# Weight products of two cross-attentions dealt out over four slots, tables moved behind the moments, operands padded to 128 rows

**Trace summary.** The page is one execution under the profiler, slowest core; times in us unless marked ns, Lnnn a source line. Parts: engine busy times, 40 slices in busy tenths (PEclk is TensorE's granted clock), DMA queues, the critical chain, the costliest instruction groups (busy, mean ns, idle before and its releaser), DMA issues. The chain is left out here.

```text
span 3198.2 us, 72026 instructions
## 1 busy us (share of the span) xinstructions
PE 2829.3 (88%) x25704; PEld 2153.0 (67%) x25739; DVE 2268.1 (71%) x5486; ACT 1887.5 (59%) x3629; POOL 1714.2 (54%) x1824
## 2 busy tenths in 40 slices
PE   7969989798999885797687899899999799998998
PEld 5757775456888654575466555688888677776665
DVE  5567764665777641786786777677777688888787
ACT  3346763355666422464676565566666588886675
POOL 2122211223555456563874366688888589887800
PEclk9999999799999886899899899999999999999999
DMA  4010001000000345000000632000000000001000
GB/s 164 1 23 14 14 9 67 7 2 8 10 7 5 121 112 117 10 6 24 13 16 14 252 89 73 3 1 0 0 0 0 6 8 6 5 5 41 29 1 27
DMA packets 95168, 104.64 MB, mean 33 GB/s; under 512 B 40716, under 2 KB 82125, under 8 KB 91984
## 3 DMA queue, kind: packets, MB, share of 16 engines
q1 hardware_dynamic: 90328, 96.08, 9.7%
q0 software_dynamic: 4608, 5.57, 1.1%
HBM read 80.84 MB, written 13.71 MB: 30 GB/s over the span
## 5 line engine op out<-in xcount | busy, mean ns | idle before, releaser
L2232 PE MATMUL bank<-l3a_ln_xnT,far 128*128 128x128 f16 x3072 | 194.4, 220 | 1.8 <-POOL l3a_ln_xnT L2046 1.8
L2232 PEld LDWEIGHTS bank<-l3a_ln_xnT,far 128*128 128x128 f16 x3072 | 181.7, 99 | 3.3 <-POOL l3a_ln_xnT L2046 2.2
L877 PE MATMUL bank<-l2f_xnT,l2f_wi 128*128 128x512 f16 x672 | 156.5, 381 | 7.0 <-POOLq L741 6.4
L3553 PE MATMUL bank<-l0x_v,l0x_pT 128*128 128x128 f32 x1024 | 133.9, 279 | 4.1 <-ACT l0x_pT L3981 2.5
L3553 PEld LDWEIGHTS bank<-l0x_v,l0x_pT 128*128 128x128 f32 x1024 | 126.8, 191 | 14.9 <-issue 5.8
L1226 PE MATMUL bank<-l3f_xnT,near 128*128 128x512 f16 x480 | 120.6, 388 | 6.9 <-DVE l3f_xnT L1011 3.5
L3146 POOL TENSOR_TENSOR l1x_prob<-l1x_prob,l1x_srec 128x512 f32<-128x512 f32 x64 | 66.7, 1043 | 111.1 <-DVE l1x_srec L2911 111.1
L1241 PE MATMUL bank<-near,l3f_h 128*128 128x256 f16 x960 | 119.1, 274 | 5.1 <-DVE l3f_h L1016 2.2
L877 PEld LDWEIGHTS bank<-l2f_xnT,l2f_wi 128*128 128x128 f16 x672 | 65.3, 98 | 77.8 <-POOLq L741 9.9
L1241 PEld LDWEIGHTS bank<-near,l3f_h 128*128 128x128 f16 x960 | 93.9, 98 | 34.4 <-DVE l3f_h L1016 4.1
L3841 DVE TENSOR_REDUCE l0x_smax<-bank 128x4 f32<-128x512 f32 x128 | 86.3, 686 | 29.1 <-PE bank L3494 27.0
(11 more groups left out here) (740 smaller groups left out, 9402.0 us busy)
## 6 DMA issues: line engine op xcount, KB each, us to landing
far<-in_l1f_in SPq DMA_DIRECT2D x32, 256.0 KB, 4.4
l2f_front<-l2f_shares SPq DMA_DIRECT2D x5, 1024.0 KB
sums<-near SPq DMA_DIRECT2D x2, 2176.0 KB, 19.3
far<-in_l1f_down SPq DMA_DIRECT2D x32, 128.0 KB, 5.0
far<-sums SPq DMA_DIRECT2D x8, 512.0 KB, 7.3
l2f_wi<-in_l2f_in SPq DMA_DIRECT2D x14, 256.0 KB, 5.9
far<-l0x_kT SPq DMA_DIRECT2D x64, 48.0 KB
far<-l2x_kT SPq DMA_DIRECT2D x32, 96.0 KB
```

The source lines that it names most:

```text
L877: last = nc.tensor.matmul(bank[:, :], wi16[n % 2][p][:, a, k, :], xnT[q][:, k, 512 * g:512 * g + 512], start=(k + p + q == 0), stop=(k == ...
L2232: last = nc.tensor.matmul(bank[:, P * j:P * j + P], w(k, 512 * c + P * j, P, p), norm.xnT[u][q][:, k, :], start=(k + p + q == 0), stop=(k ...
L3553: last = nc.tensor.matmul(b_o[:, at:at + P], pT[f % 3][:, j, :], v_all[b % NV][:, hv:hv + P], start=True, stop=True)
```

**Starting point.**

- median of 3 runs: 3204.16 us (3202.68 to 3210.98)
- profiled execution, its own time: 3199.97 us
- span of its profile: 3198.2 us
- mean granted TensorE clock: 0.951
- busy: TensorE matmul, weight load: 2829.3 us (88%), 2153.0 us (67%)
- busy: VectorE, ScalarE, GpSimd: 2268.1 us (71%), 1887.5 us (59%), 1714.2 us (54%)
- one score by key of l2a (49 rows, 512 columns): 386 ns, 64 of them
- one mask product of l1x (1 row, 512 columns): 384 ns, 64 of them

**Computes.**

```
l1x  q = LN(x) Wq (16 heads of 128), k = ctx Wk, v = ctx Wv (8 heads, each shared by 2 query heads)
     y = softmax(q k^T * scale + mask) v ;  x += y Wo
l3x  the same with 16 key heads, no mask, and q and k divided by their root mean square
l2a  grouped causal self-attention: 16 query heads of 16, 4 key heads, normalised and rotated q and k
```

**Change tried.** The merges of the output weights leave slot 2 and go into slots 3 to 6, two in each, on two banks of their own (the heads' and the outputs', not used until slots 7 and 8). The tables are made in slot 0 behind the first moments. The mask's row and the row of ones get 127 rows of zeros. In l2a the score by key reads the block-diagonal copy of the keys and both halves of the queries, 128 rows; the copy takes one row more, and GpSimd clears one column of the queries in each block.

```diff
-    MERGES = 8 + 8 * merged
+    EARLY = 8 * merged
+    MERGES = EARLY + 8
+    def merges_at(b, c_):
+        if not isinstance(b, int):
+            return ()
+        f = NC * b + c_ - (NC - 2)
+        return range(EARLY) if f == 0 else range(EARLY + 2 * f - 2, EARLY + 2 * f) if 1 <= f <= 4 else ()
...
-        b_m = core.bank[1:4] + core.bank[7:8]
+        b_early, b_late = core.bank[1:4] + core.bank[7:8], core.bank[2:4]
+        b_m = lambda n: b_early[n % 4] if n < EARLY else b_late[n % 2]
...
-            one_row = sb("one_row", [1, P], BF16)
-            mrow_b = [sb(f"mrow_b{u}", [1, HC, P], BF16) for u in range(2)]
+            one_row = sb("one_row", [P, P], BF16)
+            mrow_b = [sb(f"mrow_b{u}", [P, HC, P], BF16) for u in range(2)]
...
-                def merge():
-                    for n in range(MERGES):
-                        if n >= len(b_m):
-                            pe.wait_ge(m_lo, n - len(b_m) + 1)
+                def merge(todo):
+                    for n in todo:
+                        since(pe, m_lo, n - 3 if n < EARLY else n - 1)
...
+                    merge(merges_at(b, c_))
                     if isinstance(b, int) and NC * b + c_ == NC - 2:
-                        merge()
+                        since(pe, m_lo, EARLY)
+                        pe.wait_ge(tables_done, 1)
+                    if isinstance(b, int) and NC * b + c_ == NC + 2:
+                        pe.wait_ge(m_lo, MERGES)
...
-                dve.wait_ge(tables_in, 32)
+                def tables_part():
+                    dve.wait_ge(tables_in, 32)
+                    if merged:
+                        nc.vector.memset(one_row[:, :], 0.0)
+                        for u in range(2):
+                            nc.vector.memset(mrow_b[u][:, :, :], 0.0)
+                        dve.drain()
+                        nc.vector.memset(one_row[0:1, :], 1.0)
...
                         if ln and c_ != 1:
                             start_norm(b, u, c_)
+                        if isinstance(b, int) and NC * b + c_ == 0:
+                            tables_part()
...
-                    if isinstance(b, int) and NC * b + c_ == NC - 2:
-                        merge()
+                    merge(merges_at(b, c_))
...
-                        after(sp, s_made, UB * R * (b - 1))
+                        after(sp, st_made if kind == "grouped" else s_made, UB * R * (b - 1))
-                            rows = slice(SLOT * r, SLOT * r + KS)
+                            rows = slice(SLOT * r, SLOT * r + (KX if kind == "grouped" else KS))
...
-                        rows = slice(SLOT * u, SLOT * u + KX)
-                        last = nc.tensor.matmul(bank[:, :], kT[b % NK][rows, g % R, :],
-                                                q2T[g % 2][rows, :, :].rearrange("p j q -> p (j q)"),
+                        last = nc.tensor.matmul(bank[:, :], diagonal[b % 2][:, g % R, u, :],
+                                                q2T[g % 2][:, :, :].rearrange("p j q -> p (j q)"),
...
+                    if kind == "grouped":
+                        nc.gpsimd.memset(z[:, :, KS:KX], 0.0)
```

More of the change, by code:

```diff
@@ L2723, in _ @@
                 pe.wait_ge(weights.arrived, 16 * len(weights.todo))
-                def merge():
-                    for n in range(MERGES):
-                        if n >= len(b_m):
-                            pe.wait_ge(m_lo, n - len(b_m) + 1)
+                def merge(todo):
+                    for n in todo:
+                        since(pe, m_lo, n - 3 if n < EARLY else n - 1)
                         for at, w, left, right in products(n):
-                            last = nc.tensor.matmul(b_m[n % len(b_m)][:, at:at + w], left, right, start=True,
-                                                    stop=True)
+                            last = nc.tensor.matmul(b_m(n)[:, at:at + w], left, right, start=True, stop=True)
                         last.then_inc(m_made, 1)
-                    pe.wait_ge(m_lo, MERGES)
-                    pe.wait_ge(tables_done, 1)
                 def turn_probs(it):
@@ L2882, in _, with merge @@
             def _(dve):
-                dve.wait_ge(tables_in, 32)
[L2884 to L2895, removed]
+                def tables_part():
[6 more added lines that the diff above has]
+                        nc.vector.memset(one_row[0:1, :], 1.0)
+                        nc.vector.tensor_scalar(mrow[:, :], mrow_u8[:, :], -1.0, -NEG, ALU.add, ALU.mult)
+                        nc.vector.tensor_copy(mcol[:, :], mcol_u8[:, :])
+                    else:
+                        nc.vector.tensor_tensor(gain[:, :], gains[:, 0:1], gains[:, 1:2], ALU.mult)
+                        nc.vector.memset(one_b[:, :], 1.0)
+                        nc.vector.memset(one_h[:, :], 1.0)
+                    dve.drain().then_inc(tables_done, 1)
+                def merge(todo):
+                    for n in todo:
                         dve.wait_ge(m_hi, n + 1)
-                        nc.vector.scalar_tensor_tensor(place(n, 1), b_m[n % len(b_m)][:, :], W_SCALE, place(n, 0),
+                        nc.vector.scalar_tensor_tensor(place(n, 1), b_m(n)[:, :], W_SCALE, place(n, 0),
                                                        ALU.mult, ALU.subtract).then_inc(m_lo, 1)
@@ L2976, in start_norm @@
                     if c_ == 2 and merged:
-                        nc.vector.tensor_copy(mrow_b[u][:, :, :], mrow[:, bass.ds(P * b, P)].unsqueeze(1)
+                        nc.vector.tensor_copy(mrow_b[u][0:1, :, :], mrow[:, bass.ds(P * b, P)].unsqueeze(1)
                                               .to_broadcast([1, HC, P]))
@@ L3031, in _, with merge @@
                 norm.prime_act(act)
-                def merge():
-                    for n in range(MERGES):
+                def merge(todo):
+                    for n in todo:
                         act.wait_ge(m_made, n + 1)
-                        nc.scalar.activation(place(n, 0), b_m[n % len(b_m)][:, :], ACT.Copy, scale=W_SCALE
+                        nc.scalar.activation(place(n, 0), b_m(n)[:, :], ACT.Copy, scale=W_SCALE
                                              ).then_inc(m_hi, 1)
```

**After the run.** The edit saved 0.97% of the run time.

The changed kernel took 3176.40 us (median of 4 runs, 3172.55 to 3178.78) beside 3207.48 us before (4 runs): a ratio of 0.9903, 95% interval 0.9884 to 0.9922, so about 1% or 31 us faster. In a second series on another occasion it was 3182.44 us beside 3205.00, ratio 0.9926 (0.9912 to 0.9939). The profiled execution took 3178.78 us; that of before, 3199.97 us, was the fastest of all executions of that kernel, so the two profiles lie only 21 us apart.

What follows compares the result with a forecast made beforehand. TensorE was taken to stand still for the weights' products at the starts of l1x and l3x: 7.4 + 9.8 + 1.2 + 1.5 = 19.9 us gross, 7 us coming back, net 13 us: 3191 us, range 3184 to 3201.

Steps and rivals of the forecast that it cites:

- The tables: Made behind the first moments: 1.2 us in l1x, 1.5 us in l3x, where the gains' DMA wait now covers the moments.
- shorter fills: Start of l1x and l3x: projections start at once, no longer behind weight products; 7.4 us and 9.8 us of TensorE wait.
- the padding of l1x's mask product: Padding as a whole should bring nothing: the 49-row product already takes 386 ns for 512 columns.
- "nothing": In l2a, padding the score by key brings nothing, as TensorE is 98% busy at a granted clock of 1.00.
- GpSimd's memsets: Price of l2a's padding: a small memset for each of 16 blocks, ahead of the queries' turning.
- the other side: Strongest counter-case: memsets of about 0.55 us each reach TensorE (9 us), moved products hide behind nothing: 3211 us; no separate chance.
- The gross: Gain in l1x and l3x before repayment: 7.4 + 9.8 + 1.2 + 1.5 = 19.9 us.
- the moved products: Sixteen weight products, 13.9 us of the chain, two into each of four slots; half, 7 us, comes back.

**Why the prediction was wrong, and what it had right.**

The direction was right and the size was not: 13 us faster was forecast, 3191 us with 3184 as the fastest end, and 3176.4 us was measured.

**Two causes of about the same size can be shown, and the prediction had one of them.** They lie in two cross-attentions, l1x (with a mask) and l3x (with normed queries and keys), each a pipeline of 64 steps, called slots. The shorter fills of these pipelines gave 4.4 us in l1x and 4.3 in l3x, measured with the weight products dealt out and the tables moved, and no padding. The mask product padded to 128 rows gave 8.4 us in l1x alone, and 9 to 10 us on top of the fills (l1x took 340.5 us without it, 330.7 and 331.6 with it).

**The step that failed is the padding of l1x's mask product, put at nothing.** The prediction said that padding to 128 rows brings nothing, because the 49-row product of l2a (the grouped self-attention) already takes 386 ns for 512 columns and TensorE was busy there at full clock. That judged a product by its own duration and took l2a for both places. The duration was right (384 to 379 ns in l1x, 386 to 379 in l2a), but the cost of fewer rows lies beside the product: the weight load behind it waited 0.23 us in nearly every slot and its own up to 0.17 us, where in the changed kernel the weight load behind the 128-row product starts together with that product (both at 891.14 us). With the mask padded alone, l1x fell from 344.9 to 336.5 us, its 63 steps from the first mask product to the last by 0.15 us each, and the kernel from 3205.0 to 3191.6 us. With the mask padded to 64 rows in the changed kernel the same waits were there and l1x took 341.0 us beside 330.7 with 128 rows, so it is not the single row: the waits stood at products of 1, 49 and 64 rows between products of 128, and went with 128. Why they stand there is not shown. The Trainium skill, page "TensorEngine Tiling (Array Packing)", section Key Properties, says that changing the tiling mode drains TensorE. The waits would fit that if products of few rows run in a mode of their own, but no record here names a mode.

**In l2a "nothing" was nearly right, but for another reason than the one given.** The same waits stood there, and over 20 us of them vanished when l2a alone was padded; yet the stretch from its first to its last score by key became only 2.0 us shorter (172.4 to 170.4 us), and from the end of l1f, the part ahead, to the end of l2a it took 344.6 us instead of 344.7. TensorE, 98% busy by its records, was hardly what paced l2a: its weight loads then waited 13.3 us instead of 4.7 for VectorE's normalised input. GpSimd's memsets, priced by the prediction at 0.55 us each and up to 9 us on the other side, took 0.17 us each, and no lengthening can be seen.

**The fills were the right mechanism with the repayment mis-sized.** The prediction counted 19.9 us by which TensorE's first projections come earlier once the weight products no longer stand ahead of them; half of the 13.9 us of the moved products, 7 us, were to come back in the slots that take them in, which leaves 13 us. The gross was right: with the weight products dealt out and the tables moved, and no padding, TensorE's first projection came 8.5 us earlier in l1x and 11.2 in l3x, 19.7 us together. But l1x became 4.4 and l3x 4.3 us shorter, 8.7 us net: 11 us came back, not 7. In l1x the lead was down to 4.3 us by the third row of sums and stayed there to the end. In l3x TensorE waited 2.85 us for the last output weight at the end of slot 6; with that wait moved to the first use of the banks the third row of sums came 1.3 us earlier than in the changed kernel as profiled in the second series. In the profile of the first series the scores behind this wait also ran at a lower granted clock (1.46 instead of 0.83 us), but in that of the second they took 0.84 us, so that was the luck of one execution. The tables brought the normalisation of l1x forward by 1.6 us without the new memsets and by 0.7 us with them, where 1.2 was forecast, and that of l3x by 1.5 us as forecast (5.3 us after the end of the part ahead, then 3.8).

**What is not settled.** l1x and l3x together give 18 us, which would have made about 3190 us of the measured 3207.5, close to the forecast by luck: the fills were taken 4 us too large and the mask 8 to 10 us too small. The medians differ by 31 us in one series and 23 in the other. The traces show what part of the rest is. Between the two first profiles, 21 us apart, another 4.4 us lie in l1f, which the change does not touch: the same 296 matmuls ran there at a mean granted clock of 0.79 before and 0.90 after, in 73.4 and 69.0 us. The second profile of the changed kernel and those of the kernels with one part had 0.79 to 0.81 and 73.1 to 73.5 us again, two variants of the changed kernel 0.87 to 0.90 and 67.1 to 68.9. As the changed kernel shows both, the change does not fix this; whether it makes the higher clock more likely is open. Parts that run before any changed code differ as much: l0x took 302.7 to 308.6 us in these profiles, l1a 150.1 to 154.1. The last 10 us of the 31 stand in no trace: the profiled execution of before was 7.5 us faster than that kernel's median, that of the changed kernel 2.4 us slower than its own.

**What to carry to other kernels.**

Price a matmul by the weight loads around it, not by its own duration: a few waits put down to "issue" beside a product of fewer rows, in a stretch where TensorE seems 100% busy, can be time on the path. Pad such an operand to the rows of its neighbours where TensorE sets the pace; where TensorE then only waits longer for another engine, as in l2a, expect little (2 us for 20 us of waits). When a block of preparation is dealt out over a filling pipeline, put the last wait where the result is first needed, and count most of the block's in-order work as coming back (11 of 13.9 us here).

**What the runs showed of the hardware.**

The penalty of a product with fewer rows was the same for 1 and for 64 rows: the weight loads waited up to 0.17 us before it and 0.23 us behind it, and 64 such products cost 10.2 and 10.3 us in the changed kernel (306.3 and 306.4 us from first to last against 296.1 with 128 rows). TensorE counted as busy for 280.0 of 280 us in the middle of l1x (780 to 1060 us, before) while these waits, 15.0 us in the 270 us from 780 to 1050, stood in it, as the ends of matmuls are modelled: a share of 100% does not exclude time to be won on TensorE itself.
